# Graph layer and expert layer on one core: counted blank rows, and column sums planned block by block

**Profile.** One profiled execution on the slowest core, in us unless ns is written; L12 is line 12 of the kernel. 1 busy time (PEld: TensorE's weight loads), 2 busy tenths in 40 slices (PEclk: granted clock), 3 DMA queues, 4 the chain that ended last, 5 costly groups with the idle time before them and its releaser, 6 DMA issues.

```text
span 3152.0 us, 35665 instructions
## 1 busy us (share of the span) xinstructions
PE 2756.7 (87%) x11082; PEld 1936.5 (61%) x11082; DVE 1254.9 (40%) x3060; ACT 363.9 (12%) x950; POOL 1771.7 (56%) x1835
## 2 busy tenths in 40 slices
PE   3996678587887789899999999999889996999985
PEld 1475555364655556566555555444578886999974
DVE  7566433243443424434444433300144333333338
ACT  2600000000000000000000000000034342333330
POOL 4777777777777777777777777730022223332220
PEclk9998888798999899999999999999999997999998
DMA  9796456878888888875666665332355546888865
GB/s 269 150 334 219 150 183 203 291 268 302 313 298 311 289 304 315 298 237 171 184 179 179 184 177 141 83 85 82 130 180 166 169 133 201 247 247 249 249 203 195
DMA packets 490717, 675.29 MB, mean 214 GB/s; under 512 B 91640, under 2 KB 397509, under 8 KB 488098
## 3 DMA queue, kind: packets, MB, share of 16 engines
q1 hardware_dynamic: 230888, 367.72, 38.1%
q10 hardware_dynamic: 197546, 276.62, 25.8%
q0 software_dynamic: 62096, 28.66, 3.6%
HBM read 476.41 MB, written 304.14 MB: 248 GB/s over the span
## 4 chain that ended last, share of the span: by engine, by line
PE 79%; DMA 9%; issue 5%; DVE 3%; DVEq 1%; ACT 1%; ACTq 1%; SPq 0%; POOL 0%; POOLq 0%
PE row L1260 32%; PE row L1263 15%; PE col L1286 8%; DMA room<-adj 8%; PE col L1273 7%; PE row L1362 6%; PE col L1371 6%; PE row L1223 2%; DMA adj<-zeros 1%; PE eq L1353 1%; DVEq L1193 1%; PE row L1315 1%; DVE room L1201 0%; DVE stats L1174 0%; ACTq L687 0%
## 5 line engine op out<-in xcount | busy, mean ns | idle before, releaser
L650 POOL DMA_INDIRECT adj<-tot_all,idx_all x1612 | 1554.3, 964 | 526.4 <-issue 488.1
L1260 PE MATMUL row<-room 128*128 128x512 f32 x2352 | 1038.9, 602 | 136.9 <-issue 136.2
L1260 PEld LDWEIGHTS row<-room 128*128 128x128 f32 x2352 | 454.1, 194 | 695.2 <-issue 692.8
L1263 PE MATMUL row<-room 128*128 128x256 f32 x2450 | 539.7, 380 | 4.8 <-DMA room<-adj 4.8
L1263 PEld LDWEIGHTS row<-room 128*128 128x128 f32 x2450 | 467.5, 191 | 90.1 <-issue 28.5
L1007 DVE TENSOR_TENSOR room<-row,room 128x256 f32<-128x256 f32 x49 | 20.8, 425 | 974.6 <-PE row L1263 974.6
L1273 PE MATMUL col<-room 128*128 128x256 f32 x1190 | 281.3, 396 | 102.7 <-DMA room<-adj 94.0
L661 POOL DMA_INDIRECT slot_in<-room,pos_t x98 | 95.4, 974 | 440.3 <-DVE pos_t L1104 417.5
L1273 PEld LDWEIGHTS col<-room 128*128 128x128 f32 x1190 | 234.0, 199 | 147.4 <-DMA room<-adj 100.5
L667 POOL DMA_INDIRECT moe_out<-room x113 | 120.6, 1067 | 317.9 <-DVE room L1161 313.8
L1286 PE MATMUL col<-room 128*128 128x256 f32 x1260 | 293.7, 392 | 6.3 <-DMA room<-adj 5.5
(11 more groups left out here) (174 smaller groups left out, 1614.4 us busy)
## 6 DMA issues: line engine op xcount, KB each, us to landing
room<-adj SPq DMA_DIRECT2D x422, 448.0 KB, 4.9
adj<-zeros ACTq DMA_DIRECT2D x45, 3136.0 KB, 19.3
slot_in<-blank ACTq DMA_DIRECT2D x16, 6450.0 KB
room<-in_L_ffn_w SPq DMA_DIRECT2D x113, 512.0 KB, 4.4
room<-adj SPq DMA_DIRECT2D x155, 256.0 KB, 6.4
adj<-tot_all,idx_all POOLq DMA_INDIRECT x1612
room<-slot_in SPq DMA_DIRECT2D x113, 129.0 KB, 2.7
room<-in_L_ffn_b SPq DMA_DIRECT2D x113, 128.0 KB, 4.0
```

The source lines that it names most:

```text
L650: pool.indirect_dma_start(adj[:, :], bass.IndirectOffsetOnAxis(ap=idx_all[:, col:col + 1], axis=0), tot_all[:, col:col + 1], None).then_in ...
L1260: last = pe.matmul(row_bank[w % 2][:, :].rearrange("p (h d) -> p h d", h=2), block_, yz(s), start=(s == 0), stop=(s == W - 1))
L1263: last = pe.matmul(row_bank[w % 2][:, D:2 * D], block_, yz(s)[:, 1, :], start=(s == 0), stop=(s == W - 1))
```

**Timings so far.**

- time, median of 3 runs: 3154.45 us (3153.56 to 3157.36)
- profiled execution: 3153.9 us, its span 3152.0 us
- TensorE busy (matmul): 2756.7 us, 87%
- GpSimd / VectorE / ScalarE busy: 1771.7 / 1254.9 / 363.9 us
- chain that ended last: TensorE 79%, DMA 9%, issue 5%, VectorE 3%
- row sums L1260, L1263: 1038.9 and 539.7 us busy
- column sums L1273, L1286: 281.3 and 293.7 us busy
- DMA: 675.29 MB, 490,717 packets

**Reference program.**

```python
h = layernorm(x)
o = 0
for k in range(2):                       # two hops
    h = segment_sum(edge_weight[:, None] * h[src], dst, 6250)
    o = o + h @ W[k]
x = x + o + bias
t = layernorm(x)
# 16 experts, two for each token
v, idx = top_k(t @ gate_w + gate_b, 2)
p = softmax(v)
moe = sum(p_k * (relu(t @ w1[e_k] + b1[e_k]) @ w2[e_k] + b2[e_k]) for k in range(2))
out = x + layernorm(t + moe) * gamma + beta
```

**Change tried.** Three parts. (1) The 16 blanks of whole expert regions go; after the last token is counted, VectorE adds the counts to the regions' starts (`fill_row`), and SyncE and ScalarE each fill 128 rows behind the last token of eight experts, at an address read at run time. The spare slots are blanked in one DMA, as before. GpSimd no longer waits for the blanks ahead of its scatter. (2) A column job is now two windows by one to three blocks, planned in blocks; up to window 25 a job may have one or two, from window 26 on three. (3) The w1 of the first four tiles are issued by ScalarE, b2 has its own semaphores, gamma and beta are loaded later into a reused buffer, and the first two windows are zeroed from a longer row of zeros (896 instead of 224 elements a run).

```diff
+ZEROS = 7 * P
-MM = 0.436
+WIDE = 3
+BLOCK_US = 0.434
-POOL_T0 = 28.0
-LANDING = 12.0
-LATE = 24.0
+POOL_T0 = 38.0
+LANDING = 12.2
+ROWS_T0 = 177.0
+FULL = 26
 def plan_columns():
-    free = 178.0
-    level = [a for a in range(PAIRS)]
+    def ready(w):
+        return POOL_T0 + POOL_US * (chunk_at(w + 1) if w + 1 < W else COLS) + LANDING
+    free = ROWS_T0
+    level = [2 * a for a in range(PAIRS)]
     after = []
     for w in range(W):
-        ready = POOL_T0 + POOL_US * chunk_at(w + 1) + LANDING
-        free = max(free, ready) + (W + w) * MM
+        free = max(free, ready(w)) + (W + w) * BLOCK_US
         jobs = []
-        until = POOL_T0 + POOL_US * (chunk_at(w + 2) if w + 2 < W else COLS) + LANDING + LATE
-        whole = (w + 1) // 2
-        while w + 1 < W:
-            b = min((level[a] for a in range(whole)), default=whole)
-            a = next((a for a in range(whole) if level[a] == b and b < whole), None)
-            if a is None or free + 4 * MM > until:
+        until = ready(w + 1) + (3.0 if w < FULL else 24.0) if w + 1 < W else 0.0
+        pairs = [a for a in range(PAIRS) if 2 * a + 1 <= w]
+        while pairs:
+            a = min(pairs, key=lambda a: (level[a], a))
+            n = min(WIDE, w + 1 - level[a])
+            if n <= 0 or (n < WIDE and w >= FULL):
                 break
-            jobs.append((a, b))
-            level[a] += 1
-            free += 4 * MM
+            took = 2 * n * BLOCK_US
+            if free + took > until:
+                break
+            jobs.append((a, level[a], level[a] + n))
+            level[a] += n
+            free += took
...
-        def blank_slots(eng, e):
...
+        def blank_spare(eng):
+            eng.dma_start(slot_in[X * CAP:NSLOT, :], blank[X * P:FILLS * P, :]).then_inc(slots_blank, 16)
+        def blank_tail(eng, e):
+            at = eng.value_load(fill_row[0:1, e:e + 1], min_val=e * CAP, max_val=e * CAP + CAP - P)
+            eng.dma_start(slot_in[bass.ds(at, P), :], blank[e * P:(e + 1) * P, :]).then_inc(slots_blank, 16)
...
             sp.wait_ge(a_used, take())
+            sp.wait_ge(tails_known, 1)
+            for e in range(X // 2):
+                blank_tail(sp, e)
             sp.wait_ge(steps_ready, 1)
-            for s in range(4):
-                load_w1(s, expert_of(s))
             sp.wait_ge(slots_blank, 16 * (X + 1))
...
-            pool.wait_ge(slots_blank, 16 * (X + 1))
...
-                    if c - LEAD - 1 >= 12 and c - LEAD - 13 <= X:
+                    if c == LEAD + 8:
                         act.wait_ge(blank_out, 48)
-                        blank_slots(act, c - LEAD - 13)
+                        blank_spare(act)
...
+            act.wait_ge(tails_known, 1)
+            for e in range(X // 2, X):
+                blank_tail(act, e)
             act.wait_ge(steps_ready, 1)
+            for s in range(4):
+                load_w1(act, s, expert_of(act, s))
...
             dve.wait_ge(counted, 2)
+            dve.tensor_tensor(fill_row, row_bank[1][0:1, 3 * P:3 * P + X], slot_base[0:1, :], ALU.add)
+            dve.drain()
+            dve.memset(done[:], 0.0).then_inc(tails_known, 1)
...
-            def sum_column(q, a, b):
+            def sum_column(q, a, s0, s1):
                 slot = next_slot()
                 wait(pe, col_kept, q - CB + 1)
-                pe.wait_ge(y_kept, 2 * b + 2)
-                for n, (v, blocks) in enumerate(column_blocks(a, b)):
+                pe.wait_ge(y_kept, s1)
+                for n, (v, blocks) in enumerate(column_blocks(a, s0, s1)):
                     for s in blocks:
-                        at = (2 * n + s - 2 * b) * P
+                        at = (n * (s1 - s0) + s - s0) * P
...
+            pe.matmul(row_bank[1][0:1, 3 * P:3 * P + X], ones[:, 0:1], routed[PAIRS % 2][:, 0, :], start=True, stop=True)
...
```

More of the change, by code:

```diff
@@ L122 @@
 W2_Y = 8
-assert all(2 * max(a, n) >= 4 * W2_Y for a, n in enumerate(LEVEL))
+assert all(max(2 * a, n) >= 4 * W2_Y for a, n in enumerate(LEVEL))
 X = 16
@@ L165, in tok_shape, with column_blocks @@
     return (LASTR if v[-1] == W - 1 else P), len(v)
-def column_blocks(a, b):
-    return [(v, [s for s in (2 * b, 2 * b + 1) if v <= s]) for v in windows_of(a)]
+def column_blocks(a, s0, s1):
+    return [(v, range(max(s0, v), s1)) for v in windows_of(a)]
 def last_blocks(a):
-    return [(v, max(v, 2 * LEVEL[a])) for v in windows_of(a)]
+    return [(v, max(v, LEVEL[a])) for v in windows_of(a)]
 def last_pieces(a):
@@ L292, in build @@
         step_row = used[0:1, 2 * P:4 * P].bitcast(I32)
+        fill_row = used[0:1, 4 * P + 2 * D:4 * P + 2 * D + X].bitcast(I32)
+        gamma_sb = used[:, 4 * P:4 * P + D]
+        beta_sb = used[:, 4 * P + D:4 * P + 2 * D]
         idx_tmp = sb("idx_tmp", [P, 3, FIRST], I32)
         spare_at = sb("spare_at", [P, 2, FIRST], I32)
-        zeros = sb("zeros", [P, 256])
+        zeros = sb("zeros", [P, ZEROS])
         ident = sb("ident", [P, P])
@@ L311, in build @@
         bias_sb = sb("bias_sb", [P, D])
-        gamma_sb = sb("gamma_sb", [P, D])
-        beta_sb = sb("beta_sb", [P, D])
         gate_w_sb = sb("gate_w_sb", [P, DH, X])
@@ L354, in build @@
         gw_in = sem("gw_in")
+        affine_in = sem("affine_in")
         ends_copied = sem("ends_copied")
@@ L403, in build @@
         cumulated = sem("cumulated")
+        tails_known = sem("tails_known")
         steps_found = sem("steps_found")
@@ L410, in build @@
         xs_in = sems("xs_in", XR)
+        b2_in = sems("b2_in", XR)
         w1_in = sems("w1_in", 4)
@@ L459, in load_ext, with fill_window, expert_of, load_w1 @@
                     eng.dma_start(target, view).then_inc(ext_in[c % 3], 16)
-        def fill_window(eng, w):
+        def fill_window(eng, w, run=224):
             wait(eng, zeroed[w % ZS], 16 * (w // ZS))
-            eng.dma_start(adj_w[w, :, 0:W * P].rearrange("p (a b) -> p a b", b=224),
-                          over(zeros[:, :], 0, [[0, W * P // 224], [1, 224]])).then_inc(zeroed[w % ZS], 16)
-        def blank_slots(eng, e):
[L468 to L475, removed]
+            eng.dma_start(adj_w[w, :, 0:W * P].rearrange("p (a b) -> p a b", b=run),
+                          over(zeros[:, :], 0, [[0, W * P // run], [1, run]])).then_inc(zeroed[w % ZS], 16)
+        def blank_spare(eng):
[3 more added lines that the diff above has]
+            eng.dma_start(slot_in[bass.ds(at, P), :], blank[e * P:(e + 1) * P, :]).then_inc(slots_blank, 16)
         def piece_of(v, s0, s1):
             return adj_w[v, :, s0 * P:s1 * P]
+        def expert_of(eng, s):
+            return eng.value_load(step_row[0:1, P + s:P + s + 1], min_val=0, max_val=X - 1)
+        def load_w1(eng, s, e):
+            eng.dma_start(w1_r[s % 4], w1[bass.ds(e, 1)].rearrange("e (k p) f -> p (e k) f", p=P)).then_inc(w1_in[s % 4], 16)
         def ring_count():
@@ L504, in _ @@
             sp.dma_start(gate_w_sb[:], gate_w.rearrange("(k p) e -> p k e", p=P)).then_inc(params_in, 16)
-            for target, row in ((bias_sb, gnn_bias), (gamma_sb, gamma), (beta_sb, beta), (gate_b_sb, gate_b)):
+            for target, row in ((bias_sb, gnn_bias), (gate_b_sb, gate_b)):
                 sp.dma_start(target[:], as_row(row).partition_broadcast(P)).then_inc(params_in, 16)
@@ L559, in _ @@
                     sp.dma_start(slot, piece_of(w, s, s + PIECE)).then_inc(arrived, 16)
-                for a, b in COLUMNS[w]:
+                for a, s0, s1 in COLUMNS[w]:
                     slot, arrived = next_slot()
-                    sp.dma_start(slot[:, 0:4 * P].rearrange("p (n k) -> p n k", n=2),
-                                 adj_w[2 * a:2 * a + 2, :, 2 * b * P:(2 * b + 2) * P].rearrange("n p k -> p n k")).then_inc(arrived, 16)
+                    sp.dma_start(slot[:, 0:2 * (s1 - s0) * P].rearrange("p (n k) -> p n k", n=2),
+                                 adj_w[2 * a:2 * a + 2, :, s0 * P:s1 * P].rearrange("n p k -> p n k")).then_inc(arrived, 16)
             for i, a in enumerate(ORDER):
@@ L569, in _ @@
                     sp.wait_ge(a_used, W * (W // PIECE) + sum(len(jobs) for jobs in COLUMNS))
+                    for target, row in ((gamma_sb, gamma), (beta_sb, beta)):
+                        sp.dma_start(target, as_row(row).partition_broadcast(P)).then_inc(affine_in, 16)
                 if i < X // 2:
                     sp.dma_start(w2_sb[:, 2 * i * FH:2 * (i + 1) * FH, :], w2[2 * i:2 * i + 2].rearrange("e (k p) d -> p (e k) d", p=P)).then_inc(w2_in, 16)
[L574 to L578, removed]
             sp.wait_ge(a_used, take())
+            sp.wait_ge(tails_known, 1)
+            for e in range(X // 2):
+                blank_tail(sp, e)
             sp.wait_ge(steps_ready, 1)
-            for s in range(4):
-                load_w1(s, expert_of(s))
             sp.wait_ge(slots_blank, 16 * (X + 1))
@@ L588, in _ @@
                 at = sp.value_load(step_row[0:1, s:s + 1], min_val=0, max_val=NSLOT - P)
-                e = expert_of(s)
```

(40 more changed lines are left out.)

**Outcome.** Faster: a run takes 2.6% less time than it did.

The changed kernel takes 3072.32 us (median of 4 runs, 3068.69 to 3073.73) against 3154.84 us of the kernel before in the same comparison (3153.56 to 3157.36): ratio 0.9736, 95% interval 0.9719 to 0.9753. It is faster by 82.5 us; the forecast was 3071 us, 3044 to 3104.

The account below looks back on a forecast made before the run. TensorE was taken to bound the kernel almost everywhere, with its idle time during the scatter to be won. The terms 80 + 10 - 5 - 3 gave about 82 us less: 3071 us, 3044 to 3104 in 8 of 10 cases.

Parts of the forecast that it names:

- Up to window 23 the rows should follow GpSimd: While windows are scattered, row 24, at 1189.6 us, could start near 1106 without the blanks: about 80 us less.
- The blanks cost by their 100 MB: On ScalarE's queue, the rows fall behind GpSimd while slots are blanked; the change takes these 100 MB away.
- One blank is 49.7 us in flight: On ScalarE's queue, one 6.45 MB blank takes 49.7 us; beside it a column job waits 13.8 us for its load.
- From about 1600 us TensorE is never idle, so a lead lasts: After about 1600 us TensorE has no idle time, so a lead won before lasts to the end.
- Single-block jobs take 10 us more of the later idle time and cost 5 us: Even windows' columns summed in their own gap win perhaps 10 us; twice as many small jobs before window 26 cost 5.
- The fills behind the last tokens delay the first slot load by 3 us: Passage to the experts: 16 fills after the last count make the first slot load, issued at 2624.1 us, 3 us later.
- The way to the slower side: Column loads themselves cause the lag; more small jobs add a microsecond per window, end fills too: near 3180 us; slower 0.03.
- the lag: Rows falling behind GpSimd's rate between row 10 and row 24, while ScalarE's queue blanks the slots: 84 us.
- The sum of 80 + 10 - 5 - 3 = 82: Whole kernel: rows following GpSimd 80, later idle time 10, less small jobs 5 and later slot load 3: about 82 us less.
- the first term: Rows up to row 24 following GpSimd again once the blanks are gone: about 80 us less.
- the others: Remaining terms: 10 us won from later idle time, 5 us lost to small jobs, 3 us to the later first slot load.

**Why the prediction was right, and what in it was wrong.**

The main cause is the removal of the 16 large blanks, beside which TensorE waited 94.0 us for the loads of its column jobs; after the change it waits for none of them between the rows. With this part alone the kernel took 3078.2 us against 3150.5, a gain of 72 us or 2.3%, where the whole change gained 82.5 us or 2.6% in its own comparison. With the new column plan alone it took 3365.0 us.

- *Up to window 23 the rows should follow GpSimd, and they fell behind it by 84 us because of the blanks: about 80 us to win.* Right in the main. With the whole change row 24 started at 1104.5 us, where GpSimd's rate had put it at 1106, and row 48 came 87.0 us earlier. With the blanks gone and the old column plan row 24 came 68.4 us earlier and row 48 83.2: the last 16.7 us at row 24 came with the rest of the change and were mostly not kept.
- *The blanks cost by their 100 MB.* The prediction told the blanks by their size and gave no other cause; their bytes were not it. With half of each region blanked at the old place the kernel was no faster than with all (3159.9 against 3150.5 us), and with all of the bytes moved in runs of 4 KB only 3085.8 us. What cost was the packets: on an engine that held a blank, every packet of a load waited for one blank packet of 44 KB and 1.63 us, so that a column load with 16 packets on each engine landed after 27.8 us in the median. With packets of 4 KB a turn was 0.19 us and the landing 7.0 us. That the blank was then also on more engines may have a part in it, which was not tried apart. The Trainium skill, "DMA: Bandwidth & Descriptors", section "Queues, rings and completion order", says that each DMA engine goes round between the queues that have work, packet by packet. The trace agrees: 30 packets of either queue in the same 5 us, 15 of either where the blank held half as many engines, and 339 of either with the small packets; a column load's packet is here one run of 1 KB.
- *One blank is 49.7 us in flight.* A misread row: it is the time of the issuing instruction on ScalarE's queue. With small packets that instruction took 9.6 us (median) and the blank 43.4 us to land. The sum did not hang on it.
- *From about 1600 us TensorE is never idle, so a lead lasts.* Not quite: in the kernel before it was idle for 18.3 us between 2200 and 2350 us, and 35.8 us passed between the last column sum and the first expert product. The lead lasted all the same, 87.0 us at row 48 and 86.5 at the last column sum.
- *Single-block jobs take 10 us more of the later idle time and cost 5 us.* The net was 3.8 us by row 48, near the 5 forecast, but made elsewhere, and 1.8 us of lead were there at row 10 already; what of it is the plan's and what the smaller changes' was not tried apart. Between 800 and 1200 us TensorE was busy for 381.4 us with the new plan and for 367.9 with the old one and counted blanks: the even windows' gaps were used and nothing of the 5 us was seen. Between 1200 and 1600 it was 389.5 against 398.2: the new plan has no column job in window 26 and one in window 27, and idles there.
- *The fills behind the last tokens delay the first slot load by 3 us.* Mis-sized: from the end of the last column sum the first slot load came 4.4 us later than before (34.4 against 30.0 us) and the first product 5.8 us later (41.6 against 35.8). The two queues issue eight fills each for 9 us, SyncE waits another 3.3 us for their landing, and with w1 issued by ScalarE the load itself lands later. Issuing w1 from ScalarE moved that load 3.0 us ahead and gave 2.1 back.
- *The way to the slower side: the lag is the column loads' own, and more small jobs bring it near 3180 us.* It did not happen: with the blanks gone and the column loads as they were, row 24 already came 68.4 us earlier, and without blanks a one-block load lands after 2.3 us. Beside the blanks the small jobs' cost is real and larger: 3365.0 us.

The sum of 80 + 10 - 5 - 3 = 82 came out as 83.2 + 3.8 - 6 = 81, against 80.9 us between the two profiled spans. That it came so close is in part luck: the first term was 3.2 us too small, and the others together gave 4.2 us less than forecast. The large term was close because the lag was read as a distance between two rows and GpSimd's rate, which held whatever made it.

**What to carry to other kernels.**

When loads that an engine waits for share the DMA engines with a background copy, look at the size of the copy's packets before its bytes: two queues whose packet counts agree in a short stretch are taking turns, and each small packet then costs one large one. Drop the copy, or cut its runs to a few KB: here the one gained 72 us and the other 64. Smaller loads with as many packets are no cure while the copy runs: more and smaller column loads cost 214 us beside the large packets and still 124 us beside the small ones. Where a stage falls behind the engine that feeds it, the distance of two of its steps against the feeder's rate gives what can be won, even if the cause is not yet known.

**What the runs showed of the hardware that was not expected.**

A DMA of half the bytes took half of the engines for as long: 30.7% of 16 engines against 61.3%, at the same 3 packets per engine in 5 us (30 / 9.8 and 15 / 4.9). And beside the large packets the slowest loads of 128 KB landed as late as those of 256 KB with as many runs: up to 29.3 us after their issue against up to 30.7, and TensorE waited up to 23.9 us for the former and up to 15.8 us for the latter.
